# Self-attention of a decoder layer: VectorE's ropes ahead of its weighting, and v projected ahead of the last q/k transposition

### What is the reference?

```python
x = x + attn(layernorm(x))
# attn, for each sequence:
qkvg = x @ w_attn                       # 16 q heads, 8 k heads, 8 v heads of 64; 8 gates
log_g = log_sigmoid(6.906768 + qkvg[..., QKV:])
q, k = rope(q), rope(k)                 # k and v are each shared by two q heads
s = einsum('bthd,bshd->bhts', q, k) / 8
logits = 2 * log(abs(s) + 1e-30) + log_G[t] - log_G[s]    # log_G = cumsum(log_g), causal mask
a = exp(logits - max(logits))
y = einsum(a, v) / (sum(a) + 1e-6)
y = (y - mean(y)) / sqrt(var(y) + 1e-9) * ln_w
return y @ w_proj
```

### What does the change do?

The list `mid`, TensorE's program and ScalarE's program put v's projection (and its copy out of PSUM) between the last attended group and QT2, the transposition of the roped k, where it was last in the turn. On VectorE the two sums of squares of the older sequence go ahead of x's low half; the weighting of group 1 goes from between the ropes of q0 and q1 to behind the gate, that of group 2 from there to the end, next to group 3. GpSimd's order follows VectorE's. The instructions are the same.

```diff
--- before.py
+++ after.py
@@ -483,7 +483,7 @@
         w_parts = [slice(0, QC), slice(QC, QC + KC), slice(QC + KC, G + 8)]
 
         mid = ["xT", "tr0", "tr1", "q0", "AV0", "q1", "AV1", "yT0", "yT1", "g", "k", "wproj", "tr2", "tr3", "QT0", "AV2",
-               "QT1", "AV3", "QT2", "D0", "D1", "v"]
+               "QT1", "AV3", "v", "QT2", "D0", "D1"]
 
         def rows_at(b):
             return 0 <= b - 1 < B
@@ -668,10 +668,10 @@
                 if rows:
                     attend(it, 3)
                 if nxt:
+                    qk_cols(it, "v", QC + KC, 512)
                     qk_turn(it, 2)
                     decays(it, 0)
                     decays(it, 1)
-                    qk_cols(it, "v", QC + KC, 512)
 
         @block.scalar
         def _(act):
@@ -768,11 +768,11 @@
                 if rows:
                     take_rows(it, 3)
                 if nxt:
+                    bank = it.filled(act, "v")
+                    nc.scalar.copy(v_sb[(it.rep + 1) % 2][:, :, 0:HD], bank[:, :].rearrange("p (h d) -> p h d", d=HD)).then_inc(v_done, 1)
                     take_qk(it, 2)
                     take_decay(it, 0)
                     take_decay(it, 1)
-                    bank = it.filled(act, "v")
-                    nc.scalar.copy(v_sb[(it.rep + 1) % 2][:, :, 0:HD], bank[:, :].rearrange("p (h d) -> p h d", d=HD)).then_inc(v_done, 1)
 
         @block.vector
         def _(dve):
@@ -877,14 +877,14 @@
                 if it.rep == -1:
                     dve.wait_ge(rstd_done, 1)
                     normal_x(it, 1)
+                if out:
+                    spread(it, 2, 2)
+                    spread(it, 2, 3)
                 if nxt:
                     bank = it.filled(dve, "xT")
                     dve.wait_ge(xT_hi_done, it.at(1, 2))
                     nc.vector.tensor_tensor(xT_lo[:].rearrange("p a b -> p (a b)"), bank[:, 0:D],
                                             xT_hi[:].bitcast(F32).rearrange("p a b -> p (a b)"), ALU.subtract).then_inc(xT_done, 1)
-                if out:
-                    spread(it, 2, 2)
-                    spread(it, 2, 3)
                 if it.rep == -1:
                     split_weights()
                     dve.wait_ge(tab_in, 48)
@@ -893,8 +893,6 @@
                     weigh(it, 0)
                 if nxt:
                     rope(it, 0, "q0")
-                if cur:
-                    weigh(it, 1)
                 if nxt:
                     rope(it, 1, "q1")
                 if out:
@@ -904,7 +902,7 @@
                     bank = it.filled(dve, "g")
                     nc.vector.tensor_scalar(z[:], bank[:, 0:8], 6.906768, None, ALU.add).then_inc(z_done, 1)
                 if cur:
-                    weigh(it, 2)
+                    weigh(it, 1)
                 if nxt:
                     rope(it, 2, "k")
                     dve.wait_ge(sp_done, it.at(1, 2))
@@ -931,6 +929,7 @@
                 if 0 <= it.rep <= 2 and it.m is None:
                     statistics(*x_parts[it.rep + 1], 2, 6 + 6 * it.rep)
                 if cur:
+                    weigh(it, 2)
                     weigh(it, 3)
                 if rows:
                     spread(it, 1, 0)
@@ -1009,12 +1008,10 @@
                     scale_rows(it, 0)
                 if nxt:
                     rope_add(it, 0)
-                if cur:
-                    scale_rows(it, 1)
                 if nxt:
                     rope_add(it, 1)
                 if cur:
-                    scale_rows(it, 2)
+                    scale_rows(it, 1)
                 if nxt:
                     pool.wait_ge(lg_hi_done, it.at(1, 2))
                     if it.rep >= 0:
@@ -1025,6 +1022,7 @@
                 if 0 <= it.rep <= 2 and it.m is None:
                     x_rstd(it.rep + 1)
                 if cur:
+                    scale_rows(it, 2)
                     scale_rows(it, 3)
                 if rows:
                     if out:
```

### What did one profiled run look like?

How to read it: one execution, slowest core, us unless ns; L and a number is a source line. 1 busy time by engine, 2 the same in 40 slices (tenths; PEclk the granted TensorE clock), 3 DMA queues, 4 the chain that set the end, 5 groups by cost and what they waited for, 6 DMA issues and landing times. The chain is left out here.

```text
span 1788.2 us, 39227 instructions
## 1 busy us (share of the span) xinstructions
PE 1614.8 (90%) x12597; PEld 1424.5 (80%) x12629; DVE 1221.9 (68%) x2517; ACT 867.8 (49%) x1925; POOL 881.5 (49%) x845
## 2 busy tenths in 40 slices
PE   5789999999999999969999999999899759999990
PEld 4678888888888888758889899888888648888880
DVE  6778887877887887648777777778876564223532
ACT  3445555555555555534444444444355356544440
POOL 4578887877887887722222222222245534202505
PEclk8899999999999999979999999999999879999995
DMA  5800000000000000012000000000011143323633
GB/s 166 300 1 1 0 0 0 0 0 0 0 0 0 0 0 0 2 49 89 7 12 6 6 6 6 6 11 7 7 36 46 44 133 100 107 73 100 185 94 115
DMA packets 62207, 76.69 MB, mean 43 GB/s; under 512 B 6336, under 2 KB 54720, under 8 KB 62144
## 3 DMA queue, kind: packets, MB, share of 16 engines
q1 hardware_dynamic: 56000, 59.08, 10.2%
q0 software_dynamic: 6144, 16.79, 3.1%
HBM read 42.81 MB, written 33.03 MB: 42 GB/s over the span
## 5 line engine op out<-in xcount | busy, mean ns | idle before, releaser
L1589 POOL TENSOR_TENSOR p<-p,rden 128x512 f32<-128x512 f32 x128 | 131.3, 1048 | 375.3 <-DVE rden L1448 375.2
L956 POOL TENSOR_TENSOR t<-t 128x512 f32<-128x512 f32 x96 | 164.2, 1711 | 25.9 <-DVE t L789 25.3
L1911 DVE TENSOR_TENSOR hT_lo<-ring,hT_hi 128x512 fp32r<-128x512 f32 x78 | 53.9, 691 | 163.9 <-ACT hT_hi L1826 163.8
L553 PE MATMUL ring<-wa_lo,xT_hi 128*128 128x512 f32 (+1 forms) x320 | 134.9, 422 | 32.2 <-DVE t L789 27.6
L1959 POOL DMA_INDIRECT yg<-ys_dram,take_at x64 | 62.4, 976 | 182.6 <-SPq L1715 106.2
L962 POOL TENSOR_TENSOR f_sb<-var_y,pow_half 128x4 f32<-128x4 f32 x128 | 141.9, 1108 | 8.5 <-DVE var_y L819 8.5
L585 PEld LDWEIGHTS ring<-v,aT 128*128 128x128 f32 x1024 | 128.5, 191 | 11.8 <-issue 1.5
L689 ACT ACTIVATE aT<-ring 128x512 f32<-128x512 f32 x128 | 73.2, 600 | 126.1 <-PE ring L575 126.1
L585 PE MATMUL ring<-v,aT 128*128 128x65 f32 x1024 | 130.4, 271 | 2.1 <-ACT aT L689 1.0
L554 PE MATMUL ring<-wa_hi,xT_lo 128*128 128x512 f32 (+1 forms) x320 | 120.4, 376 | 0.0
L555 PE MATMUL ring<-wa_hi,xT_hi 128*128 128x512 f32 (+1 forms) x320 | 120.2, 376 | 0.0
(11 more groups left out here) (235 smaller groups left out, 5534.6 us busy)
## 6 DMA issues: line engine op xcount, KB each, us to landing
xg<-xs_dram SPq DMA_DIRECT2D x78, 128.0 KB
ys_dram<-y_out SPq DMA_DIRECT2D x78, 128.0 KB
xs_dram<-zero_row SPq DMA_DIRECT2D x1, 6016.0 KB, 26.4
c_sb<-in_ctx SPq DMA_DIRECT2D x16, 256.0 KB, 2.8
raw<-in_w SPq DMA_DIRECT2D x1, 4096.0 KB, 14.9
raw<-in_w SPq DMA_DIRECT2D x8, 512.0 KB, 8.2
out<-yg SPq DMA_DIRECT2D x32, 128.0 KB, 2.1
xs_dram<-zero_row SPq DMA_DIRECT2D x1, 3968.0 KB, 36.2
```

Of the source, the lines that this page charges most:

```text
L553: nc.tensor.matmul(out, a_hi[:, k, :], w_lo[:, k, cols], start=(k == 0), stop=False)
L956: nc.gpsimd.tensor_tensor(t1[j][:], t1[j][:], t2[j][:], ALU.add).then_inc(rope_added, 1)
L1589: nc.gpsimd.tensor_tensor(p_sb[i][:], p_sb[i][:], rden[:, i, :].rearrange("p (h o) -> p h o", o=1).to_broadcast([P, 4, P]), ALU.mult).then ...
```

### How long did it take before?

| | before |
|---|---|
| median of three runs | 1786.06 us |
| profiled execution's own time | 1790.24 us |
| its span | 1788.2 us |
| TensorE matmul (PE) busy | 1614.8 us, 90% |
| VectorE (DVE) busy | 1221.9 us, 68% |
| GpSimd (POOL) busy | 881.5 us, 49% |
| ScalarE (ACT) busy | 867.8 us, 49% |
| 150 to 760 us, self-attention: PE, DVE, POOL, ACT busy | 578.30, 478.08, 479.04, 341.57 us of 610 |
| the same stretch: granted TensorE clock | 0.98 |

### What did the forecast say?

The prediction took TensorE to bound self-attention: a new wait of 0.98 to 1.66 us a turn against 1.05 saved, taken as +0.35 us over 29 turns, about +10 us, giving 1797 us, range 1777 to 1813.

### Did it help?

The edit cost 2.4% of the run time.

| | before | after |
|---|---|---|
| median | 1785.24 us (4 runs) | 1829.18 us (4 runs, 1826.25 to 1829.76) |
| ratio, with its 95% interval | 1 | 1.0235 (1.022 to 1.025) |
| profiled execution: time, span | 1790.24, 1788.2 us | 1828.67, 1827.0 us |
| PE, DVE, ACT, POOL busy | 1614.8, 1221.9, 867.8, 881.5 us | 1624.4, 1232.9, 870.6, 882.2 us |
| mean turn from the fourth on | 22.47 us | 23.84 us |

What follows compares the result with a forecast made beforehand.

Steps and rivals of the forecast that it cites:

- The old wait, of g's projection for the rope of q1: TensorE's wait on VectorE in nearly every turn, 27.6 us over 29 turns; forecast to go, saving 0.95 us a turn.
- The normalised x becomes the new wait: At the end of VectorE's turn, a second weighing was to make x late for TensorE, by 0.98 to 1.66 us.
- This wait: TensorE's wait for the normalised x: one more weighing of 1.62 or 2.30 us less 0.64, so 0.98 to 1.66 us.
- a slack of 0.64 us: Before the change, VectorE has x normalised at 423.12 and TensorE transposes it at 423.76; this was subtracted from the weighing.
- Its meeting with GpSimd's scaling: If the moved weighing's product on VectorE meets GpSimd's work, it takes 1.36 instead of 0.68 us, the weighing 2.30.
- The net: Per turn, new wait of 0.98 to 1.66 us against 1.05 us saved: -0.1 to +0.6 us, +0.35 taken.
- v's projection, moved ahead of the last transposition: On TensorE, it was to cover a short wait for GpSimd's rope addition, worth perhaps 0.1 us a turn.
- the early variance sums: On VectorE, they move into a stretch that waits for the transposed x anyway, and were to bring nothing by themselves.
- The way to the other side: VectorE's tail starts earlier than needed, the 27.6 us wait goes without a new one: about 1759 us; chance of faster 0.24.

### Why was the prediction wrong: the right wait, mis-sized, and a fall of the clock that was left out?

The prediction said 1797 us (1777 to 1813); the change took 1829.18 us, 2.35% more than before. It forecast the direction, and it named the wait that decides. It missed the size: about 11 us were forecast, 44 us measured. Two steps failed: the wait for the normalised x was taken as 0.98 to 1.66 us and measured 1.83 to 1.92, and the fall of the clock behind it, 23 us, had no term in the sum. The second took the time out of the range: with the clock kept full the kernel took 1806.3 us.

**Main cause.** VectorE does one more weighting between the low half of the decay and the next normalised x. TensorE's first job of a turn (one turn is one sequence, counted from that job to the next such job) reads that x, so TensorE waits 1.8 to 1.9 us at the start of each of the 26 turns from the fourth on, and 67.0 us in all 30 turns. With x normalised ahead of the two weightings, and all else of the change kept, the kernel took 1760.89 us: 68 us less. The wait costs in two ways. The first three turns end at the same time in both kernels, so the 26 behind them count. A turn at full clock grew from 22.33 to 22.94 us; over 26 turns that is some 16 us. And in 15 of the 26 the TensorE clock fell to half for some 3 us behind the wait, which made those turns 24.50 us long: 23 us in all. (Before, such falls in 4 turns cost some 4 us, so the 26 turns are 35.6 us longer.) With the idle time filled by matmuls that nobody reads, and x equally late, the clock stayed full and the kernel took 1806.3 us, 23 us less.

**The old wait, of g's projection for the rope of q1, should go, 0.95 us a turn: right.** Its 27.6 us are absent from the list. With x made ahead of the weightings the mean turn is 21.44 us against 22.47 before, 1.03 less; 0.14 of that are the falls of the clock before, as 22.33 us was the turn at full clock.

**The normalised x becomes the new wait: right.** 67.0 us of TensorE's waits are for it.

**This wait was put at 0.98 to 1.66 us a turn: a further weighting of 1.62 or 2.30 us, less a slack of 0.64 us, with VectorE's tail (from the addition of the projected output to x) starting earlier by as much as TensorE wants x earlier. Wrong, this is the first step that failed.** The wait was 1.83 to 1.92 us. Counted from the first transposition, TensorE wanted x at 22.33 us before and at 22.90 - 1.83 = 21.07 after: 1.26 us earlier. VectorE's addition of the projected output to x, at 416.90 before, which the prediction took for the tail's start, came earlier nearly as much, but it did not set when the tail ended. The low half of the decay behind it did, and its end follows GpSimd: the two engines make the two halves of the decay at the same time from operands in SBUF, and VectorE's ends 1.08 us after GpSimd's in the turns at full clock of both kernels. GpSimd and VectorE before the change (timelines):

```profile
416.26 1.90 POOL L511 TENSOR_TENSOR d_hi<-after,lg_hi 128x1024 fp32r<-128x1024 f32 x1 [0.68 <-DVE lg_hi L917]
...
417.24 2.00 DVE L511 TENSOR_TENSOR d_lo<-after,lg_lo 128x1024 fp32r<-128x1024 f32 x1
...
438.60 1.90 POOL L511 TENSOR_TENSOR d_hi<-after,lg_hi 128x1024 fp32r<-128x1024 f32 x1 [0.69 <-DVE lg_hi L917]
```

GpSimd and VectorE after the change:

```profile
409.63 1.90 POOL L511 TENSOR_TENSOR d_hi<-after,lg_hi 128x1024 fp32r<-128x1024 f32 x1 [0.69 <-DVE lg_hi L915]
...
410.07 2.54 DVE L511 TENSOR_TENSOR d_lo<-after,lg_lo 128x1024 fp32r<-128x1024 f32 x1
...
432.54 1.90 POOL L511 TENSOR_TENSOR d_hi<-after,lg_hi 128x1024 fp32r<-128x1024 f32 x1 [0.68 <-DVE lg_hi L915]
```

Before, GpSimd's half ended at 418.16 and VectorE's at 419.24; after, at 411.53 and 412.61. VectorE's half began 0.44 us after GpSimd's, no longer 0.98, and it took 2.54 us in place of 2.00 (means over the turns 2.54 and 1.91): the earlier start went into a longer instruction. The Trainium skill, in "SBUF — State Buffer", section "Who interferes with whom", says that a VectorE instruction with two SBUF inputs contends with a GpSimd instruction that reads SBUF, and that the port pair which they share is an exclusive lock. The trace agrees, as far as the constant 1.08 us goes. So the tail hangs on the gate's logarithm, which starts GpSimd's half, and that moved by only 0.48 us: GpSimd's half starts 438.60 - 423.76 = 14.84 us into the turn before, 432.54 - 418.18 = 14.36 after. The slack of 0.64 us, less 1.26 - 0.48 = 0.78 us, less 1.61 us for the weighting, gives a wait of 1.75 us; 1.83 to 1.92 were measured, part of the rest being the 0.06 us from x's end to TensorE's start. The weighting itself was priced right at its lower bound: 8.48 us from the start of GpSimd's half to x's end, against 6.87 before. Its meeting with GpSimd's scaling, for which up to 0.68 us more were allowed, did not lengthen it: the product took 0.69 us.

**The net was put at -0.1 to +0.6 us a turn, and +0.35 taken: the turns at full clock measured +0.61, at the bound of that; the mean of all 26 measured +1.37.** The term that the prediction left out is the clock: it priced TensorE's wait as its length alone. Behind the old wait, 1.1 us in most turns, the clock fell in 4 of 26 turns. Behind one wait of 1.83 to 1.92 us it fell in 15. Why in these and not in the other 11, whose waits are as long, the runs do not show. The Trainium skill has the same danger in "TensorE: Matmul & The Clock Gate", section "HAM oscillation — how this bites in real kernels": a loop that leaves TensorE idle once in each round throttles it again in every round. The page's example has longer gaps than these; the trace shows the same in 15 of 26 turns, behind waits of 1.83 to 1.92 us, and not in every round.

**v's projection, moved ahead of the last transposition, was to cover a short wait for GpSimd's rope addition, worth perhaps 0.1 us a turn, and the early variance sums to bring nothing: the size was wrong, and with x late the sign too.** With the weightings left in place, v's new place and the early variance sums together gained 10.5 us (1776.24 us); which of the two does it was not tried. With the weightings moved, v's new place lost 23 us (1806.15 us with v put back, against 1829.18): it covered one wait of 0.83 us, and the time went to the wait for x, which had been 0.87 us and became 1.9, and behind that one the clock fell in 15 turns.

**The way to the other side**, that the wait goes without a new one, at 1759 us, did not come about in the change; its number is near what the change gives once x stands ahead of the two weightings, 1760.89 us. That is in part chance: other short waits came up, 0.38 us a turn, and the falls of the clock before went as well.

### What carries over to other kernels?

Work that is moved off one wait can land in front of another, as here. Before moving it, list what the engine still owes the next round behind the new place, and put first what another engine's first instruction needs; here that one reordering turned a loss of 2.4% into a gain of 1.4%. A wait of TensorE is not priced by its length alone: count in the trace whether the clock falls behind it. Here two short waits of nearly the same sum were 23 us cheaper than one long one. When a stretch should start earlier, look at which of its inputs ends it, and not only at the one that releases its first instruction.

### What did the runs show of the hardware that was not expected?

- The granted clock is sensitive to single waits well under 2 us in an otherwise full loop. With two waits of 0.83 and 0.87 us in each turn it never fell in 26 turns; with one of about 1.1 us it fell in 4 of 26; with one of 1.83 to 1.92 us in 15 of 26, and then stayed at 0.50 for about 3 us. These are counts of this loop, not a threshold.
- TensorE work without a use can pay: eight matmuls a turn, 1.7 us of otherwise idle time, made the kernel 23 us faster.
- VectorE's `tensor_scalar` with one SBUF tensor is lengthened beside GpSimd, too: the normalised x took 0.70 us at the end of the tail (mean over the turns, before and after the change), and 1.37 us (mean) where it was made ahead of the weightings, beside GpSimd's rope addition.
